# The exponents of a state-space chunk as differences of running sums, in two fp32r passes

## The edit

The running sums of `a` within each chunk, which the kernel computes anyway for its decays, are split into a part rounded to fp32r and the rest (`cums`), transposed once per tile (`p_cumT`), and laid out as rows: `rise` holds them along the free side, one row per chunk, head and part, `fall` the negated ones as weights. The exponents of a chunk are then one fp32r product of `fall` and `rise`, and a second fp32r product adds -2^40 where a token would see a later one. So `gm` is a plain copy, and `st` is gone. The calls of all engines are put in a new order, also where no computation is changed; one small input, `which_row`, is loaded. Cut to its core:

```diff
+KR, SHUT = 2 * 2 * NC * NH, -2.0 ** 40            # NC = 4 chunks, NH = 4 heads: KR = 64
...
-        st, L, mt = ring("st", 2, [P, NH, Q]), ring("L", 2, [P, NH, Q]), ring("mt", 2, [P, NH, Q])
+        cums = sb("cums", [P, P], F32R)
+        rise, fall = sb("rise", [P, NH, Q], F32R), sb("fall", [P, NC, Q], F32R)
+        L, mt = ring("L", 2, [P, NH, Q]), ring("mt", 2, [P, NH, Q])
...
-        p_ds = bank_ds[:, 0:DI]
+        p_ds, p_cumT = bank_ds[:, 0:DI], bank_ds[:, DI:DI + P]
...
             sp.dma_start(par[:, :, :], d["par"]).then_inc(s_par, 16)
+            sp.dma_start(which_row[:, :], d["which_row"]).then_inc(s_par, 16)
...
# GpSimd
-            def steps(g):
-                n, c = divmod(g, NC)
-                at(pool, a_ready, n + 1)
-                at(pool, diff_full, g - 1)
-                v.tensor_tensor(st[g % 2][:, :, :], a[n % 2][:, c, :].unsqueeze(2).broadcast_to([P, NH, Q]),
-                                tri.unsqueeze(1).broadcast_to([P, NH, Q]), ALU.mult).then_inc(st_ready, 1)
+            def row_constants():
+                pool.wait_ge(s_cst, 16)
+                pool.wait_ge(s_par, 48)
+                v.tensor_scalar(shut[:, :], low, SHUT, None, ALU.mult).then_inc(zeros_set, 1)
+                v.tensor_scalar(ident_r[:, :], ident, 1.0, None, ALU.mult).then_inc(zeros_set, 1)
+                v.tensor_scalar(rise[:, :, :], which_row[:, 0:NH].unsqueeze(2).broadcast_to([P, NH, Q]), 1.0, None, ALU.mult)
+                v.tensor_scalar(fall[:, :, :], which_row[:, NH:].unsqueeze(2).broadcast_to([P, NC, Q]), 1.0, None, ALU.mult)
...
# TensorE
+            def turn_sums(n):
+                at(pe, cums_step, 2 * (n + 1))
+                at(pe, ds_full, NC * n)
+                turn(p_cumT, cums[:, :].bitcast(F32), ident).then_inc(cumT_full, 1)
...
             def differences(g):
-                at(pe, st_ready, g + 1)
+                at(pe, span_ready, 2 * (g // NC + 1))
                 at(pe, L_ready, g)
-                mm(p_diff[:, :, :], low, st[g % 2][:, :, :], start=True, stop=True).then_inc(diff_full, 1)
+                mm(p_diff[:, :, :], fall[:, g % NC, :], rise[:, :, :], start=True, stop=False)
+                mm(p_diff[:, :, :], ident_r[:, :], shut[:, :].unsqueeze(1).broadcast_to([P, NH, Q]), start=False, stop=True).then_inc(diff_full, 1)
...
# VectorE
+            def split_sums(n):
+                at(dve, decay_ready, n + 1)
+                at(dve, cumT_full, n)
+                k = NC * NH
+                parts = cums[:, 0:KR].rearrange("p (a b k) -> p a b k", a=2, b=2)
+                cum = p_sums[:, 0:k].unsqueeze(1).broadcast_to([P, 2, k])
+                v.tensor_copy(parts[:, :, 0, :], cum).then_inc(cums_step, 1)
+                dve.wait_ge(cums_step, 2 * n + 1)
+                v.tensor_tensor(parts[:, :, 1, :], cum, parts[:, :, 0, :].bitcast(F32), ALU.subtract).then_inc(cums_step, 1)
+
+            def spans(n):
+                at(dve, cumT_full, n + 1)
+                at(dve, diff_full, NC * n)
+                k = KR // 2
+                v.tensor_tensor(rise[0:k, :, :], p_cumT[0:k, :].unsqueeze(1).broadcast_to([k, NH, Q]),
+                                which_row[0:k, 0:NH].unsqueeze(2).broadcast_to([k, NH, Q]), ALU.mult).then_inc(span_ready, 1)
+                v.tensor_tensor(fall[k:KR, :, :], p_cumT[k:KR, :].unsqueeze(1).broadcast_to([k, NC, Q]),
+                                which_row[k:KR, NH:].unsqueeze(2).broadcast_to([k, NC, Q]), ALU.mult).then_inc(span_ready, 1)
...
             def chunk_front(g):
-                v.tensor_tensor(gm[b][:, :], p_g, tri, ALU.mult).then_inc(gm_ready, 1)
+                v.tensor_copy(gm[b][:, :], p_g).then_inc(gm_ready, 1)
...
# order of the calls on TensorE, the start of it
             turn_in(0)
+            stay_warm(5, p_out)
+            project_dt(0)
+            project_x(0, 2)
             project_x(0, 0)
-            project_dt(0)
             project_x(0, 1)
-            project_x(0, 2)
+            sums(0)
             project_z(0, 0)
+            turn_sums(0)
+            turn_in(1)
+            project_z(0, 1)
             differences(0)
-            sums(0)
-            project_z(0, 1)
-            turn_in(1)
-            stay_warm(5, p_out)
+            differences(1)
             project_dt(1)
...
# order of the calls on VectorE, the start of it
             softplus_out(0)
+            convolution(0, 2, 0)
             convolution(0, 0, 0)
+            split_sums(0)
+            convolution(0, 2, 1)
+            spans(0)
+            convolution(0, 2, 2)
             convolution(0, 1, 0)
-            convolution(0, 2, 0)
-            convolution(0, 2, 1)
-            convolution(0, 2, 2)
...
+def row_choice():
+    r = np.arange(P)
+    head, chunk = r % NH, r // NH % NC
+    same_head, same_chunk = head[:, None] == np.arange(NH), chunk[:, None] == np.arange(NC)
+    return (np.concatenate([same_head, np.where(r[:, None] < KR // 2, 1.0, -1.0) * same_chunk], 1) * (r < KR)[:, None]).astype(np.float32)
```

More of the change, by code:

```diff
@@ L840, in _ @@
             differences(2)
+            turn_y(0)
             chunk_back(1)
+            project_out(0)
+            differences(3)
             chunk_front(3)
-            turn_y(0)
-            differences(3)
-            project_out(0)
             chunk_back(2)
@@ L852, in _ @@
             chunk_back(3)
+            sums(1)
             project_out(2)
+            turn_sums(1)
+            turn_y(3)
+            chunk_front(4)
+            project_out(3)
             differences(4)
[L855 to L858, removed]
+            chunk_front(5)
             differences(5)
             chunk_back(4)
-            chunk_front(5)
             turn_in(2)
@@ L864, in _ @@
             chunk_front(6)
+            turn_y(4)
             project_x(2, 1)
             project_dt(2)
-            turn_y(4)
+            project_x(2, 0)
+            chunk_front(7)
             chunk_back(5)
+            differences(7)
             project_x(2, 2)
             project_out(4)
-            differences(7)
-            chunk_front(7)
+            chunk_back(6)
             turn_y(5)
-            project_x(2, 0)
-            chunk_back(6)
+            sums(2)
+            project_out(5)
+            chunk_back(7)
+            turn_y(6)
+            turn_sums(2)
             project_z(2, 0)
-            project_out(5)
             project_z(2, 1)
[L879 to L882, removed]
             chunk_front(8)
             project_out(6)
+            mean_weight(1)
+            differences(8)
+            turn_y(7)
+            project_out(7)
+            chunk_front(9)
             differences(9)
[L886 to L889, removed]
             chunk_back(8)
             differences(10)
+            turn_in(3)
             chunk_front(10)
+            differences(11)
+            project_x(3, 0)
+            project_dt(3)
             turn_y(8)
-            turn_in(3)
+            project_x(3, 1)
             chunk_back(9)
-            project_x(3, 0)
+            project_x(3, 2)
             project_out(8)
-            project_x(3, 1)
-            project_dt(3)
             chunk_front(11)
+            chunk_back(10)
             turn_y(9)
-            differences(11)
-            project_x(3, 2)
-            chunk_back(10)
             project_z(3, 0)
@@ L909, in _ @@
             turn_y(10)
+            sums(3)
+            project_out(10)
+            turn_sums(3)
+            turn_y(11)
+            chunk_front(12)
+            project_out(11)
             differences(12)
-            chunk_front(12)
-            project_out(10)
-            sums(3)
             chunk_front(13)
-            turn_y(11)
             differences(13)
-            project_out(11)
             chunk_back(12)
@@ L920, in _ @@
             chunk_front(14)
+            ffn_turn(0)
+            differences(15)
+            turn_y(12)
             chunk_back(13)
[L922 to L926, removed]
             ffn_up(0, 0)
             ffn_up(0, 1)
-            differences(15)
+            chunk_front(15)
+            project_out(12)
             ffn_up(0, 2)
+            ffn_up(0, 3)
+            chunk_back(14)
+            ffn_down(0, 0)
             turn_y(13)
-            ffn_up(0, 3)
-            ffn_down(0, 0)
             ffn_down(0, 1)
@@ L1015, in _ @@
             experts_in(2)
+            stay_warm(2, flat4(p_diff))
             experts_in(3)
@@ L1239, in _ @@
             rstd(0)
+            rstd(1)
             affine(0)
+            softplus(0)
             rates()
[L1242 removed]
+            leave(0, 2)
             leave(0, 0)
[L1244 removed]
+            decays(0)
             leave(0, 1)
[L1246 to L1247 removed]
+            affine(1)
             between(0)
@@ L1255, in _ @@
             silu_bc(0)
+            silu_z(0, 1)
             leave(1, 0)
             tables("natural_log_exp")
+            between(1)
             leave(1, 1)
-            between(1)
-            softplus(1)
```

(103 more changed lines are left out.)

350 lines of the change are left out of this document (169 added, 181 removed).

## The program it belongs to

```python
def step(state, inputs):                      # layer 0: selective state space, 2 layers, 4 heads of 64
    dA_t, dt_t, x_t, B_t, C_t = inputs
    state = dA_t[:, :, None, None] * state + (dt_t[:, :, None] * x_t)[..., None] * B_t[:, None, None, :]
    y_t = jnp.einsum('bhpn,bn->bhp', state, C_t)
    return (state, y_t)
...
dt = softplus(dt + dt_bias); xBC = silu(causal_conv(xBC) + conv_b); dA = exp(-exp(A_log) * dt)
y = y + D * xh;  y = y * silu(z);  y = y * rsqrt(mean(y * y) + EPS) * rms_w;  h = y @ out_w.T + res
```

## The kernel as it stood

| what | value |
|---|---|
| measured, median of 3 runs | 227.55 us (227.17 to 227.97) |
| the profiled execution, its own time | 227.32 us |
| its span, slowest core | 225.5 us |
| TensorE matmul busy | 196.2 us (87%), 1094 instructions |
| VectorE busy | 173.1 us (77%), 440 instructions |
| ScalarE busy | 134.1 us (59%), 328 instructions |
| GpSimd busy | 112.7 us (50%), 132 instructions |
| chain that ended last | PE 51%, DVE 27%, issue 10%, POOL 4%, DMA 3% |

### Its profile

One profiled execution on the slowest core, in us unless ns is written; L12 is line 12 of the kernel. 1 busy time (PEld: TensorE's weight loads), 2 busy tenths in 40 slices (PEclk: granted clock), 3 DMA queues, 4 the chain that ended last, 5 costly groups with the idle time before them and its releaser, 6 DMA issues.

```text
span 225.5 us, 3741 instructions; the slowest of 8 cores (222.3 to 225.5 us)
## 1 busy us (share of the span) xinstructions
PE 196.2 (87%) x1094; PEld 154.1 (68%) x1094; DVE 173.1 (77%) x440; ACT 134.1 (59%) x328; POOL 112.7 (50%) x132
## 2 busy tenths in 40 slices
PE   7599999999898999499999979999999591398791
PEld 3257678877687768378779837877779491396581
DVE  6459799797998799976958973585678789966953
ACT  3256978947688669475656358544767304746620
POOL 0166298866655917548967046400365495201800
PEclk9758999999999999969999999999999998579998
DMA  5999900000000000000000000000000000000000
GB/s 122 333 303 243 308 15 4 0 1 3 1 0 3 0 0 1 1 3 0 0 3 0 4 0 0 1 0 3 0 0 4 0 0 0 1 3 0 0 0 23
DMA packets 3802, 7.81 MB, mean 35 GB/s; under 512 B 1523, under 2 KB 1779, under 8 KB 3655
## 3 DMA queue, kind: packets, MB, share of 16 engines
q1 hardware_dynamic: 3783, 7.58, 11.5%
HBM read 7.45 MB, written 0.13 MB: 34 GB/s over the span
## 4 chain that ended last, share of the span: by engine, by line
PE 51%; DVE 27%; issue 10%; POOL 4%; DMA 3%; ACT 2%; SPq 1%; DVEq 1%; POOLq 0%; ACTq 0%
PE p_diff L578 6%; DVE acc L1498 5%; PE p_y L608 4%; PE turn L555 3%; DMA row<-in_row 3%; DVE run L1724 2%; PE p_ds L612 2%; PE p_out L630 2%; PE turn L716 2%; PE p_ds L765 2%; POOL w L383 2%; PE p_y L603 2%; PE p_y L601 2%; PE turn L571 2%; POOL w L389 2%
## 5 line engine op out<-in xcount | busy, mean ns | idle before, releaser
L1498 DVE SCALAR_TENSOR_TENSOR acc<-pre,par,acc 128x512 f32<-128x512 f32 x36 | 34.8, 991 | 1.8 <-ACT acc L1089 1.6
L320 POOL TENSOR_TENSOR mt<-gm,L 128x512 f32<-128x512 f32 x16 | 21.8, 1362 | 10.4 <-DVE gm L1508 8.1
L312 POOL TENSOR_TENSOR st<-a,cst 128x512 f32<-128x512 f32 x16 | 18.6, 1177 | 15.2 <-PE p_diff L578 9.2
L383 POOL TENSOR_TENSOR w<-w,val 128x512 f32<-128x512 f32 x8 | 10.5, 1316 | 26.3 <-DVE w L1712 26.3
L578 PE MATMUL p_diff<-st,cst 128*128 128x512 f32 x32 | 17.6, 632 | 0.1
L1724 DVE TENSOR_TENSOR_SCAN run<-keep,w 128x514 f32<-128x514 f32 x8 | 12.9, 1607 | 5.8 <-POOL w L383 5.8
L555 PE MATMUL turn<-u,win 128*128 128x512 f32 x24 | 15.0, 726 | 2.6 <-ACT u L1068 2.6
L608 PE MATMUL p_y<-xdt,mt 128*128 128x64 f32 x128 | 16.1, 269 | 0.0
L608 PEld LDWEIGHTS p_y<-xdt,mt 128*128 128x128 f32 x128 | 15.6, 192 | 0.0
L1127 ACT ACT_TABLE_LOAD x12 | 15.4, 1283 | 0.2
L338 POOL TENSOR_TENSOR faded<-state,decay 128x256 f32<-128x256 f32 x14 | 9.6, 688 | 9.0 <-DVE state L1534 8.6
(11 more groups left out here) (296 smaller groups left out, 584.6 us busy)
## 6 DMA issues: line engine op xcount, KB each, us to landing
watt<-in_watt SPq DMA_DIRECT2D x1, 1536.0 KB
win<-in_win SPq DMA_DIRECT2D x2, 322.0 KB, 6.4
x<-in_x SPq DMA_DIRECT2D x2, 256.0 KB, 4.7
wvn<-in_wvn SPq DMA_DIRECT2D x1, 512.0 KB
wo<-in_wo SPq DMA_DIRECT2D x1, 512.0 KB
gproj<-in_gproj SPq DMA_DIRECT2D x1, 512.0 KB
uproj<-in_uproj SPq DMA_DIRECT2D x1, 512.0 KB
dproj<-in_dproj SPq DMA_DIRECT2D x1, 512.0 KB
```

The lines of the kernel that those rows point to most:

```text
L312: v.tensor_tensor(st[g % 2][:, :, :], a[n % 2][:, c, :].unsqueeze(2).broadcast_to([P, NH, Q]), tri.unsqueeze(1).broadcast_to([P, NH, Q]), ...
L320: v.tensor_tensor(mt[g % 2][:, :, :], gm[g % 2][:, :].unsqueeze(1).broadcast_to([P, NH, Q]), L[g % 2][:, :, :], ALU.mult).then_inc(mt_read ...
L1498: v.scalar_tensor_tensor(acc[:, j, :], pre[n % 2][:, j, k:k + TT], par[:, l, w:w + 1], acc[:, j, :], ALU.mult, ALU.add).then_inc(conv_step ...
```

## Forecast, written ahead of the run

Up to about 130 us TensorE and VectorE together were taken as the bound. TensorE -4, keep-warm -2, VectorE +1.5 and transfer +0.5 gave net -4 to -5 us: 223.0 us, range 218.5 to 227.5.

## Measured

Change in run time: -0.92%.

The changed kernel takes 225.31 us, the median of 8 runs (224.31 to 226.46), against 227.51 us for the kernel before (226.80 to 228.07). The ratio is 0.9908, with a 95% interval of 0.9880 to 0.9936: 2.1 us faster, where 4.5 us were forecast. The profiled execution took 226.46 us; its slowest core spans 224.7 us and its fastest 218.6 us. Before, the cores lay between 222.3 and 225.5 us.

What follows compares the result with a forecast made beforehand.

Steps and rivals of the forecast that it cites:

- Behind that no arithmetic is changed, only the order of calls: Behind about 130 us, past the stretch bound by TensorE and VectorE: only call order changes; no term in the sum.
- moving the keep-warm matmuls: At the start: ten matmuls (2.3 us) go into u's 3.3 us wait for parameters; about -2 us and a better clock.
- one more transfer: At the start: one more small transfer ahead costs up to 0.5 us, counted as +0.5 us.
- TensorE's saving: p_diff products of 16 chunks: 0.40 us saved each, -5.8 us after new transposes, some two thirds on the path, -4.
- +7 us of new work: VectorE, per tile: two splits (0.2 us each) and two spans (about 0.7 us each), 7 us over four tiles.
- -2.5 us of faster convolution: VectorE's convolution without GpSimd's st products beside it: 2 to 3 us back of 8.3 us lost to company.
- The sum of the state-space stretch: First gm to x2: TensorE -4 us and VectorE +1.5 us on the path, so 2.5 us shorter.
- The strongest way to the other side: Two VectorE-bound tiles: spans delay convolution, differences come late, 2 us lost per tile; 229 us with unlucky later order; slower 0.10.

Runs made afterwards that it cites:

- run 128*128: Not a follow-up run: in the profile rows `run` is an operand buffer of the L816 matmuls, and 128*128 is the shape printed after it.

## Looking back

### Why the direction was right and the size was wrong

The forecast was 223.0 us, 4.5 us less; the kernel came out 2.1 us faster, at 225.31 us (ratio 0.9908, 0.9880 to 0.9936). The terms of its sum make -4.0 us, so 223.0 us is already 0.5 us below what they give. **The main cause of the gain is not the arithmetic but the new order of the calls behind the state-space layers.** The kernel before with that late order alone takes 224.79 us (ratio 0.9872, 2.9 us faster), and the changed kernel with the late order taken back takes 229.02 us (ratio 1.0063, 1.4 us slower than before). Everything ahead of that point, the new exponents and the new order of the layers together, cost time: 1.4 us with the old late order (clear of the interval), 0.8 us with the new one (inside it).

| part, us | forecast | measured, mean of the cores |
|---|---|---|
| start to the first gm | -1.5 | +3.9 |
| first gm to x2 (state space, half of the feed-forward part) | -2.5 | -3.1 |
| attention | 0 | -4.1 |
| experts' part to the end | 0 | +1.0 |

**The right direction was luck.** By the forecast's own steps, all of which lie in the first two rows, the kernel would have come out slower; a part that the forecast counted as nothing made it faster. Two misses of opposite sign, 5.4 us too hopeful at the start and 3.1 us too little behind, left the gain some 2 us short.

- **"Behind that no arithmetic is changed, only the order of calls", counted as 0: wrong, and it decides the direction.** It brought 2.9 us on the old kernel and 3.5 us in the changed one. The attention stretch fell from 73.8 to 69.6 us in the mean of the cores. Before, VectorE's scans of the attention stood close behind the product that GpSimd makes for them, and waited for it 5 times, 5.8 us in all; the new list puts clips and gates of other blocks in between, and that wait is 0.0 us. The kernels with the old late order show the 5.8 us on all eight cores, those with the new one on none, whichever arithmetic they have. That it is this wait and no other of the moved calls is read from the trace; no run moved the scans alone. About 1 us of the 4.1 us goes with a higher clock (0.95 to 0.98 on most cores instead of 0.91 to 0.95). The late part is no pure gain: the experts' part grew by 1.0 us.
- **The start, counted as -2 us for moving the keep-warm matmuls (matmuls whose results nobody uses, meant to keep TensorE's clock up) into the wait for parameters, and +0.5 us for one more transfer: wrong in sign, and the largest miss.** The first chunk's gm comes 3.9 us later (28.7 against 24.9 us). The keep-warm matmuls did move into an idle stretch, but the same reordering made the first real work wait for the second half of x, in two ways. ScalarE computes tile 1's statistics ahead of tile 0's scaling, so the projections' input u starts at 11.1 instead of 8.2 us; and TensorE's first large projection writes the memory bank out of which VectorE reads the small projection's result (raw), which it does only after it has normalised tile 1. Taking back the first alone is worth 0.6 us, inside the uncertainty, because the second wait takes over. With both taken back the time is 224.24 us, 1.6 us less, and the first gm 1.7 us earlier. The better clock came only for the first moments: in the mean of the cores it rose from 0.81 to 0.88 between 8 and 16 us, but fell from 0.95 to 0.88 between 16 and 24 us and from 1.00 to 0.87 between 24 and 32 us, ahead of which the keep-warm matmuls had stood. That is worth some 1.4 of the 3.9 us, an estimate from the one core of the changed kernel that kept a clock of 1.00. The place of the keep-warm matmuls is not the only thing that decides it: with the mask products made three times, in the same order, all cores have 1.00 there. The additional transfer shows no cost: VectorE starts on the second half of x at 9.5 us in the mean with it, and at 9.1 and 9.6 us in the kernel before and in that kernel with the late order alone, which both lack it.
- **TensorE's saving, 0.40 us per chunk, two thirds of it on the path, 4 us: the instruction was priced rightly, its place on the path was not.** Two fp32r passes take 0.46 us by the distance of their starts. But with two mask passes more per chunk, an estimated 7.4 us of TensorE time in all, the kernel takes 226.15 us, only 0.8 us more (ratio 0.9944), and 2.0 us more in the state-space stretch where the clocks are equal. So a ninth to a quarter of that time lies on the path. The busy digits of TensorE had been read as a bound. From 55 to 95 us it is 93% busy in the mean of the cores and VectorE 95%; that VectorE sets the pace there is argued from this, as no run changed VectorE's work alone. The Trainium skill, page Perfetto Trace Analysis, section Identifying the Most-Contended Engine, says that matmul busy time is not a good measure of how close TensorE is to roofline, and that for VectorE busy time is a fair one. The trace agrees on TensorE: at 88% busy in the head of the profile it took the added passes for 0.8 us.
- **VectorE, +7 us of new work and -2.5 us of faster convolution: first right, second too small, and a third term missing.** The new work is 4 x 1.74 = 7.0 us. The convolution fell from 34.8 to 28.2 us, 6.6 us, as its mean went from 991 to 802 ns. But the normalisation of the second layer's input grew from 2.8 to 6.1 us with the same eight instructions (median 342 and 679 ns, and alike on the other cores); no run shows why. The three together are +3.7 us of VectorE's time, where +4.5 us were forecast.
- **The sum of the state-space stretch** (first gm to x2) was 3.1 us shorter, close to the 2.5 us forecast, but not by the steps named. If the passes saved are worth what the passes added cost, TensorE's saving is 1.3 us of it by the mean of the cores (99.4 us with the added mask passes against 98.1) and up to 2 us at an equal clock. For the rest, order or the freed GpSimd, there is no clean run: putting the old exponents into the new order gave 235.78 us, but with a new wait of 5.2 us of TensorE for GpSimd, which comes from where those calls were placed. As a price of the arithmetic that run is inconclusive.

The strongest way to the other side was named as late spans in the VectorE-bound tiles. It did not come about there: the stretch got shorter, and what cost time was the start. Open is whether the new exponents would be faster than the old ones in the old order of the layers, which no run tried, and why the clock falls behind the start.

### What to carry to other kernels

Where a change comes with new call lists, the lists are part of the change also where the arithmetic stays: put the new list of an untouched part into the old kernel first, since here that alone gave as much as the whole (2.9 and 2.1 us, not apart by their intervals). At the start, ask of each call ahead of the first real work what input it waits for; a statistic of the second tile ahead of the first tile's scaling ties the start to the second transfer, and removing one such wait gains little (0.6 us here, inside the uncertainty) while a second one, here a shared bank, ends at the same time. Before counting a saving on a busy TensorE, look which other engine is as busy in that stretch, or price it by repeating the cheap instruction. Compare stretches of two kernels on cores with the same granted clock: here stretches of the same kernel differ by 0.8 to 1.4 us with it.

### What the runs showed of the hardware that was not expected

- The convolution on VectorE, one operation with its data in SBUF, takes 734 ns at best in the changed kernel but up to 1815 ns in the kernel before, and its mean depends on what GpSimd does: 991 ns with 16 st products, 802 ns without, 854 ns in the kernel that has them back in the new order. Its total moved by 6.6 us while the 36 instructions stayed the same; their order and that of GpSimd's calls did not, and the 854 ns say that this weighs more than the 16 products themselves. The Trainium skill, page SBUF — State Buffer, section Who interferes with whom, says that a VectorE instruction with two SBUF inputs contends with a GpSimd instruction that reads SBUF. These means agree with it as far as they go; no run here took the operands apart.
- The length of the last stretch, from the attention's statistics to the end, goes with the granted clock in both orders of calls. The seven cores of the kernel before with a clock of 0.95 to 0.97 there take 23.8 to 24.0 us, and its one core with 0.92 takes 25.3 us; seven cores of the changed kernel with 0.93 take 25.2 to 25.3 us, and its one core with 0.98 takes 23.7 us. In the changed kernel a keep-warm call of four matmuls moved from behind the routing weights to ahead of experts_in(3). TensorE waits 0.65 and 0.91 us around the routing weights, and a little later the clock falls. The timeline of the slowest core:

```profile
211.87 0.44 PE L801 MATMUL p_out<-cst,e_comb 128*128 128x128 f32 x2 [0.65 <-DVE e_comb L1864]
213.22 0.38 PE L811 MATMUL p_diff<-combT,sel_r 80*128 80x256 f32 x1 [0.91 <-DVE combT L1870]
...
214.18 0.71 PE L816 MATMUL p_ds<-dproj,run 128*128 128x128 f32 x4 [0.23 <-DVE run L1875]
...
217.50 1.05 PE L816 MATMUL p_ds<-dproj,run 128*128 128x128 f32 x4
```

Four L816 matmuls take 0.71 us at 214.18 us and four more 1.05 us at 217.50 us. The granted clock of the stretch, of the kernel before and then of the changed one:

```profile
214.00:220.00 6.00, 5.33 (x39) 4.67 (x40) 3.54 (x11) 1.66 (x2) 0.00 (x0) 1.00 0.00 0
```
```profile
214.00:220.00 6.00, 5.82 (x36) 5.73 (x36) 2.81 (x8) 0.01 (x1) 0.00 (x0) 0.72 0.00 0
```

That lower clock accounts for the 1.0 us that the experts' part lost in the changed kernel; with the late order alone on the kernel before the part takes 25.7 to 26.0 us at 0.92 to 0.93, some 0.5 us of which the clock does not explain. All eight cores keep 1.00 from 205 to 217 us where the old late order was put back, and seven of eight in the kernel before; only one does in the changed kernel. No run moved the keep-warm call alone, so that it is the cause of the lower clock is argued and not shown.
